# DLRM tower on one core: the last tile's gathered tables in banks of 3, 4, 4, 4, 2, and the seventh stage behind the last gram round

## The diff under test

The last tile's 17 gathered tables go to the five banks as 3, 4, 4, 4, 2 in place of 3, 3, 4, 3, 4. The two tables that SyncE fetches for that tile are now the first two, in the first bank, and no longer the last two, in the last bank. In the second half of the last group the seventh stage M6 stands behind the gram round G1 and no longer ahead of it, on all engines. The warm products ahead of the last layers are 30 and no longer 36.

```diff
+LAST_BANKS = [3, 4, 4, 4, 2]
 LAST_STEPS = [
     "S0 G0 G1 Q0 M0 Q1 M1 M2 Q2 M3 D0 Q3 M4 Q4 M5".split(),
-    "G0 U0 M6 G1".split(),
+    "G0 U0 G1 M6".split(),
 ]
-WARM_PRODUCTS = 36
+WARM_PRODUCTS = 30
...
         def fetched_by_sp(tile, f):
-            return tile == TILE_COUNT - 1 and f > GATHERED - SP_TABLES
+            return tile == TILE_COUNT - 1 and f <= SP_TABLES
...
-        def features(u):
+        def features(u, tile=0):
+            if tile == TILE_COUNT - 1:
+                return range(1 + sum(LAST_BANKS[:u]), 1 + sum(LAST_BANKS[:u + 1]))
             return range(1 + u * GATHERED // TILE_BANKS, 1 + (u + 1) * GATHERED // TILE_BANKS)
...
-                    table = GATHERED_TABLES[GATHERED - SP_TABLES + n]
+                    table = GATHERED_TABLES[n]
...
                 for u in range(TILE_BANKS):
                     if tile >= TILES:
-                        pool.wait_ge(transposed, TILE_BANKS * (tile - TILES) + u + 1)
-                    for f in features(u):
+                        freed = next(w for w in range(TILE_BANKS) if features(u, tile)[-1] in features(w))
+                        pool.wait_ge(transposed, TILE_BANKS * (tile - TILES) + freed + 1)
+                    for f in features(u, tile):
...
             def transposes(g, buf, t2, u):
                 tile = TILES * g + t2
-                others = sum(fetched_by_sp(tile, f) for f in features(u))
-                pe.wait_ge(gathered[t2][u], 16 * (len(features(u)) * (g + 1) - others))
+                others = sum(fetched_by_sp(tile, f) for f in features(u, tile))
+                pe.wait_ge(gathered[t2][u], 16 * (len(features(u)) * g + len(features(u, tile)) - others))
                 if others:
                     pe.wait_ge(rows_fetched, 16 * SP_TABLES * P)
...
-                for i, f in enumerate(features(u)):
-                    source = last_rows[:, f - 1 - GATHERED + SP_TABLES, :] if fetched_by_sp(tile, f) else rows[:, t2, f - 1, :]
+                for i, f in enumerate(features(u, tile)):
+                    source = last_rows[:, f - 1, :] if fetched_by_sp(tile, f) else rows[:, t2, f - 1, :]
```

More of the change, by code:

```diff
@@ L299, in bank_copies, with embed_source @@
             return tile * (EVEN_BANKS if u % 2 == 0 else ODD_BANKS) + u // 2 + 1
-        def embed_source(t2, u):
-            return transpose_ps[:, (t2 * TILE_BANKS + u) % 2, 0:len(features(u)), :]
+        def embed_source(g, t2, u):
+            return transpose_ps[:, (t2 * TILE_BANKS + u) % 2, 0:len(features(u, TILES * g + t2)), :]
         def embed_target(g, t2, u):
-            f = features(u)
+            f = features(u, TILES * g + t2)
             return embed_t[:, embed_slot(g, t2), :, f[0]:f[-1] + 1].rearrange("p b n -> p n b")
@@ L466, in embed_copy @@
                 act.wait_ge(transposed, TRANSPOSE_USES * g + t2 * TILE_BANKS + u + 1)
-                nc.scalar.copy(embed_target(g, t2, u), embed_source(t2, u)).then_inc(even_copied, 1)
+                nc.scalar.copy(embed_target(g, t2, u), embed_source(g, t2, u)).then_inc(even_copied, 1)
             def mlp_copy(g, buf, m):
@@ L612, in embed_copy @@
                 dve.wait_ge(transposed, TRANSPOSE_USES * g + t2 * TILE_BANKS + u + 1)
-                nc.vector.tensor_copy(embed_target(g, t2, u), embed_source(t2, u)).then_inc(odd_copied, 1)
+                nc.vector.tensor_copy(embed_target(g, t2, u), embed_source(g, t2, u)).then_inc(odd_copied, 1)
             def lower(whole, hi, lo):
@@ L987 @@
         late[:, k:k + HALF, k - 1] = 1
-    last_ids = np.ascontiguousarray(a["ids"][B - P:, GATHERED_TABLES[GATHERED - SP_TABLES:]].T)
+    last_ids = np.ascontiguousarray(a["ids"][B - P:, GATHERED_TABLES[:SP_TABLES]].T)
     hot_ids = np.zeros((HOT_IDS_P, PAIR * GROUP), np.int32)
```

## The computation

```python
e = jnp.stack([tbl_0[ids[:, 0]], ..., tbl_25[ids[:, 25]]], axis=1)
combined = jnp.concatenate([dense[:, None, :], e], axis=1)          # 2048 x 27 x 128
inter = jnp.einsum('bnd,bmd->bnm', combined, combined)[:, TRIU_I, TRIU_J]   # 351 pairs
h = jnp.concatenate([dense, inter, dense], axis=1)
h = jnp.maximum(h @ W_top1 + b_top1, 0.0)    # 512
h = jnp.maximum(h @ W_top2 + b_top2, 0.0)    # 256
y = h @ W_top3
```

## Where the time went without the edit

| | |
|---|---|
| time, median of 3 runs | 377.58 us (375.23, 377.6, 377.58) |
| profiled execution, own time | 375.97 us |
| its span in the trace | 374.2 us |
| granted TensorE clock, mean | 0.995 of full speed |
| TensorE matmul busy | 333.9 us (89%) |
| GpSimd busy | 262.3 us (70%), nothing behind 346.4 us |
| VectorE busy | 260.3 us (70%) |
| ScalarE busy | 169.9 us (45%) |
| chain that ended last, by engine | POOL 45%, PE 23%, issue 17%, DVE 12%, DMA 2% |

### Its profile

One profiled execution on the slowest core, in us unless ns is written; L12 is line 12 of the kernel. 1 busy time (PEld: TensorE's weight loads), 2 busy tenths in 40 slices (PEclk: granted clock), 3 DMA queues, 4 the chain that ended last, 5 costly groups with the idle time before them and its releaser, 6 DMA issues.

```text
span 374.2 us, 14413 instructions
## 1 busy us (share of the span) xinstructions
PE 333.9 (89%) x6226; PEld 303.5 (81%) x6226; DVE 260.3 (70%) x207; ACT 169.9 (45%) x249; POOL 262.3 (70%) x275
## 2 busy tenths in 40 slices
PE   2987998689999999999997999989998999998787
PEld 1876897678997898888887898869887899888676
DVE  3899889888766777668666866587766866645312
ACT  2553454444454545443453544454363444544512
POOL 6777778777777777777777777777777777777000
PEclk9999999899999999999999999999999999999999
DMA  7995224241224222332224212252225222243010
GB/s 198 261 250 159 51 60 130 79 134 49 60 67 147 54 52 60 115 92 60 53 73 142 53 53 61 65 149 54 52 62 153 52 58 55 58 143 100 14 47 0
DMA packets 20038, 33.44 MB, mean 89 GB/s; under 512 B 7096, under 2 KB 12936, under 8 KB 19976
## 3 DMA queue, kind: packets, MB, share of 16 engines
q0 software_dynamic: 8720, 17.84, 18.7%
q1 hardware_dynamic: 11256, 14.68, 13.5%
HBM read 28.83 MB, written 3.68 MB: 87 GB/s over the span
## 4 chain that ended last, share of the span: by engine, by line
POOL 45%; PE 23%; issue 17%; DVE 12%; DMA 2%; ACT 1%; SPq 0%; DVEq 0%
POOL rows L449 45%; DVE one_hot L606 7%; PE hot_ps L778 4%; PE gram_ps L808 4%; PE mlp_ps L778 3%; PE transpose_ps L732 2%; PE mlp_ps L814 2%; PE mlp_ps L816 2%; PE mlp_ps L815 2%; DVE table_lo L621 1%; DMA embed_t<-table 1%; PE transpose_ps L873 1%; DVE embed_t L613 1%; DVE units L595 1%; PE transpose_ps L929 1%
## 5 line engine op out<-in xcount | busy, mean ns | idle before, releaser
L449 POOL DMA_INDIRECT rows<-table,ids_sb x270 | 261.4, 968 | 83.0 <-issue 81.4
L606 DVE TENSOR_TENSOR one_hot<-hot_ids_ps,row_numbers_sb 125x2048 fp32r<-125x2048 f32 x72 | 164.7, 2294 | 70.3 <-PE hot_ids_ps L741 68.2
L778 PE MATMUL hot_ps<-one_hot,table_hi 125*128 125x256 f32 x320 | 81.3, 291 | 1.8 <-DVE one_hot L606 1.6
L778 PE MATMUL hot_ps<-one_hot,table_lo 125*128 125x256 f32 x320 | 79.4, 285 | 1.1 <-issue 1.1
L778 PE MATMUL mlp_ps<-one_hot,table_hi 125*128 125x256 f32 x256 | 64.2, 289 | 0.4 <-DVE one_hot L606 0.4
L778 PEld LDWEIGHTS hot_ps<-one_hot,table_hi 125*128 125x128 f32 x320 | 62.0, 194 | 3.0 <-DVE one_hot L606 2.2
L778 PEld LDWEIGHTS hot_ps<-one_hot,table_lo 125*128 125x128 f32 x320 | 62.0, 194 | 1.6 <-issue 1.3
L778 PE MATMUL mlp_ps<-one_hot,table_lo 125*128 125x256 f32 x256 | 62.5, 282 | 0.0
L808 PE MATMUL gram_ps<-embed_t 128*27 128x27 f32 x4096 | 54.3, 193 | 8.6 <-issue 3.1
L808 PEld LDWEIGHTS gram_ps<-embed_t 128*27 128x27 f32 x4096 | 45.1, 104 | 20.4 <-issue 15.3
L467 ACT COPY embed_t<-transpose_ps 128x512 f32<-128x512 f32 (+1 forms) x48 | 55.1, 1147 | 8.0 <-PE transpose_ps L732 7.7
(11 more groups left out here) (85 smaller groups left out, 389.5 us busy)
## 6 DMA issues: line engine op xcount, KB each, us to landing
rows<-table,ids_sb POOLq DMA_INDIRECT x270, 2.9
last_rows<-table SPq DMA_DIRECT2D x256, 0.5 KB
embed_t<-table SPq DMA_DIRECT2D x8, 448.0 KB
bounce<-units SPq DMA_DIRECT2D x7, 448.0 KB, 2.6
scratch<-bounce SPq DMA_DIRECT2D x7, 378.0 KB
dense_sb<-dense_t SPq DMA_DIRECT2D x8, 128.0 KB
scratch<-w SPq DMA_DIRECT2D x1, 512.0 KB, 4.0
units<-w_units SPq DMA_DIRECT2D x2, 252.0 KB
```

What stands on the lines that cost most here:

```text
L449: nc.gpsimd.indirect_dma_start(rows[:, t2, f - 1, :], None, tables[table], bass.IndirectOffsetOnAxis(ids_sb[:, tile, table:table + 1], 0)) ...
L606: nc.vector.tensor_tensor(one_hot[:, k % RING], ids.to_broadcast([HOT_P, HOT_STEPS, GROUP]), row_numbers_sb[:, :, None].to_broadcast([HOT_ ...
L778: last = nc.tensor.matmul(hot_bank(n), table[:, n, step, :], one_hot[:, k % RING, step, :], start=(step == 0 and table is table_hi), stop= ...
```

## Timing with the edit

The kernel needs nearly the same time, 0.38% more.

The changed kernel takes 378.47 us (median of 32, 376.54 to 380.9), beside 376.97 us for the kernel before measured with it (median of 32, 375.23 to 379.92): ratio 1.0038, 95% interval 1.0023 to 1.0053. It is slower by 0.4%, where 376.1 us had been predicted. Its profiled execution took 378.44 us and spans 376.6 us, at a mean granted TensorE clock of 0.986 (before: 0.995). The two profiled executions (375.97 and 378.44 us) lie 2.5 us apart and the medians 1.5 us, so the pair of traces shows more than the typical difference: the trace of the kernel before is one of its faster executions.

What follows compares the result with a forecast made beforehand. The prediction took the chain of waits over TensorE in the last 45 us as the bound. Its terms summed to about 1.5 us, between 0 and 2.6, taken from 377.58: 376.1 us, range 374.3 to 378.2.

Steps and rivals of the forecast that it cites:

- The gaps as places in the program: Last gram round: waits of 1.17 and 1.65 us sit at a code place; reordered, the round ends near 353.8, not 356.4.
- The banks: Last tile: the last bank's shorter copy on ScalarE ends earlier, but the gram round still starts near 350.0; gain 0.0 to 0.2 us.
- the six warm products: Ahead of the closing layers: taking these useless products away alone frees about 0.3 us.
- the closing layers at 361.9: Start of the last layers: 356.2 + 0.7 + 1.5 + 3.5 = 361.9, against 363.4 before, with data ready earlier.
- The danger: Ahead of the closing layers: gap catches the round's end or grows, idle TensorE lowers its clock; 379.5 us; slower chance 0.03.

Runs made afterwards that it cites:

- the first experiments: Four edits of the changed kernel, run beside the kernel before (377.56 us): order undone 376.75, six useless start products fewer 373.47, four more 378.39, ten warm products 375.78.

## Looking back

### Why the prediction was wrong

The measured outcome, 0.4% slower (378.47 us beside 376.97 us), has one main cause: TensorE ran the last stretch ahead of the closing layers (those of the last group) at half clock. Moving the last gram round in front of the seventh stage left TensorE idle for 1.77 and 2.19 us with only 1.26 us of work between. Its granted clock was 1.0 until about 356.7 and 0.5 until about 363.5, and all that TensorE did there stood on the path. That cost about 2.9 us. The 2.2 us by which the packed data came earlier were worth nothing, because the closing layers waited for TensorE: even at full clock they would have begun only 0.3 us earlier than before. Point by point:

**The gaps as places in the program: right.** The prediction read two "issue" gaps (1.17 and 1.65 us, in which TensorE waits for nothing that the profile shows) as TensorE waiting for its instructions, with the last four products of the round just behind the second. With the new order the round did get in front of it: it ended at 354.23 and not at 356.44. Adding or taking away 8 or 12 instructions at the very start of TensorE's program, 350 us earlier, moved the gaps by as many: 8 more cut off the end of the last round again, 8 fewer let the four products of the seventh stage ahead of the gap, 12 fewer two dense products besides. In the traces of both kernels and the six variants 5982 products stand ahead of the first gap and 6110 ahead of the second, 128 products or 256 instructions between.

**The banks and the six warm products: harmless, but no gain shown.** The prediction gave the banks 0.0 to 0.2 us and the six warm products taken away 0.3 us. With the order alone put back, the kernel took 376.75 us beside 377.56 us before, ratio 0.998 with an interval that holds 1.0. In its trace the closing layers began 0.4 us later than before and not earlier, since they waited for the data.

**The step that failed: the closing layers at 361.9.** The prediction placed them there by adding the end of the second gap (356.2), the four products of the seventh stage (0.7), the twelve products of the last group's dense features (1.5) and 30 warm products, which have no use (3.5). It had seen that these stand on the path, and that is true: with 10 warm products in place of 30 the time fell by 2.7 us to 375.78 us, and with the data 2.6 us later it did not change (378.39 us). But all durations were those of the full clock, and one wait was missing. Measured: gap's end 356.42; seventh stage 1.66; ScalarE's copy of its result with the waits around it 0.53, for which the first dense product waits; dense products 2.90; warm products 4.49; sum 366.00. At full clock, by rows in which it was up, the three terms of TensorE are 0.95 (the row below, the same stage one group earlier, in the changed kernel), 1.7 (0.36 for the first of twelve dense products and 0.12 for each other, with 12 instructions fewer) and 3.55 (in the same kernel).

```profile
333.77 0.95 PE mlp_ps L860 x4
```

With them the sum is 363.15, against 363.44 before. So even without the clock the gain would have been 0.3 us and not 1.5: the 1.25 us over the predicted 361.9 are 0.22 from the gap's end, 0.25 from the seventh stage, 0.53 from the copy, about 0.2 from the dense and 0.05 from the warm products. The clock took the other 2.85 us: 0.71 in the seventh stage, 1.20 in the dense and 0.94 in the warm products.

**The danger was named, but as the unlikely side.** That "idle TensorE ahead of the closing layers lowers its clock" stood there with 379.5 us, a figure for which no working was given, and slower by over 1% had a chance of 0.03. That the time would stay within 1% (0.89) held. But the measured 378.47 us is nearer to 379.5 than to 376.1, and 0.3 us outside the range. What the prediction left out is that the edit that takes work from behind the gap also takes it from between the gaps: before, the seventh stage and the round made 2.08 us of work there, the gaps were 1.17 and 1.65 us, and the clock stayed at 1.0. That the idle time is what lowered it is an inference: in each of the five traces with a fall there (at 356.7 in the changed kernel, 355.9 with 8 instructions more, 354.1 with 10 warm products, 359.3 with 8 instructions fewer, 358.2 in the kernel before with 12 fewer) it came inside an "issue" gap of 1.9 to 2.5 us or at most 1.0 us behind its end, and in the three without one no gap there was longer than 1.8 us. The page "TensorE: Matmul & The Clock Gate" of the Trainium skill, Part 1, says that an idle TensorE falls to half the pulses and that the moment at which the full clock comes back varies from run to run. The trace agrees with the first (0.50 in the records). It agrees with the second too: with 10 warm products the clock came back at 364.3 and in the changed kernel at 363.5. The fall differed as well, 354.1 against 356.7, and up to there both kernels run the same instructions.

**What a median hides.** The kernel before does not always keep its clock either. Of its 25 executions beside the first experiments, the three with a mean granted clock of 0.995 took 375.22 to 376.06 us, and the eight with 0.986 took 375.95 to 379.21 us, 378.65 in the median. All 32 executions of the changed kernel have 0.977 to 0.99. Where in the kernel those executions lose the clock no trace shows.

**What the same change gives at another place.** With 12 instructions fewer at the program's start and nothing else different, the clock stayed at 1.0 in the last stretch, the closing layers began at 360.75, and the kernel took 373.47 us, 1.1% under before (0.9849 to 0.9937 of it, four executions). With 8 fewer it took 375.14 us, 0.5% under (0.9919 to 0.9977). So the outcome belongs as much to where the gaps happen to fall as to the order. What exactly keeps the clock up is open: with 8 fewer it fell in the profiled execution, though the seventh stage ran between the gaps.

### What to carry to other kernels

An "issue" gap in a stretch of many short products can be a place in the program: count the products from the start of the program to the gap and from gap to gap, and before reordering ask which instructions the gap will stand in front of and whether they are on the path. Warm products and other fillers must be sized to the time until the data comes; once the data comes earlier, or the clock is low, they are themselves what is waited for. A stretch that was near the edge of the clock's fall should be costed at both levels.

### What the runs showed of the hardware

- TensorE takes 256 short instructions (128 products of 27 columns and their weight loads) in 1.26 us, but in these stretches the next 256 came only about 3.7 us after the last: gap ends at 352.46 and 356.18 before, 352.97 and 356.42 after, and 3.45 to 3.92 us apart in all eight traces. A 16 KB transfer is seen 2.2 to 2.6 us ahead of the end of a gap.
- The gaps stand behind product 5982 and product 6110 in all eight traces, whatever the products there are. Not every such place has a gap in every execution: one of 1.45 us at 296.73 is in the trace of the kernel before with 12 instructions fewer and not in that of the changed kernel with 12 fewer, whose program is the same there.
- 12 instructions fewer at the start of TensorE's program of 12,440 changed the changed kernel's time by 1.3% (378.47 to 373.47 us, in different comparisons: 0.4% over and 1.1% under the kernel before).
- At a granted clock of 0.5 a product of 256 columns took 0.21 us in place of 0.12.
